# Weight loads of ranks 1 to 7 issued by SyncE, casts and low halves one slot sooner, in an FFN and mixture-of-experts kernel on one Trainium2 core

## What was changed

SyncE issues the loads of ranks 1 to 7 in its loop of slots: rank 1 whole at slot 1, the quarters of rank r at slots 8r - 11 to 8r - 8 of its loop (before: at slots 8r - 15 to 8r - 12 of ScalarE's loop). ScalarE's cast of rank r moves from its slot 8r - 3 to 8r - 4, VectorE's halves from its slots 8r - 2 and 8r - 1 to 8r - 3 and 8r - 2. TensorE's and GpSimd's programs are unchanged.

```diff
--- before.py
+++ after.py
@@ -685,9 +685,13 @@
                 store_z(sp, 0, part)
             sp.wait_ge(z_out[0], 48)
             sp.wait_ge(slots_done, 1)
-            of_rank = [sp.value_load(PERM[0:1, r:r + 1], min_val=0, max_val=E - 1) for r in range(1)]
+
+            def expert_of(r):
+                return sp.value_load(PERM[0:1, r:r + 1], min_val=0, max_val=E - 1)
+
+            first = expert_of(0)
             for k in range(KD):
-                load_expert(sp, 0, of_rank[0], k)
+                load_expert(sp, 0, first, k)
             sp.sem_inc(z_out[1], 1)
             sp.wait_ge(z_done, NG + SPLIT[1])
             store_z(sp, 1, 0)
@@ -696,6 +700,8 @@
             for half in halves:
                 sp.wait_ge(z_out[1], half)
                 sp.sem_inc(z_free, 1)
+
+            expert = [None]
 
             def rows_of(m, i, _):
 
@@ -708,6 +714,21 @@
                     for j, count in enumerate(counts):
                         sp.wait_ge(y_out[j], count)
                 sp.sem_inc(rows_free, 1)
+                if m == 1:
+                    sp.wait_ge(conv_done, 2 * NG)
+                    sp.wait_ge(tab_done, NK // CC)
+                    second = expert_of(1)
+                    for k in range(KD):
+                        load_expert(sp, 1, second, k)
+                r, k = (m + 11) // E, (m + 11) % E
+                if 2 <= r < E and k < KD:
+                    if k == 0:
+                        expert[0] = expert_of(r)
+                        if r == 2:
+                            sp.wait_ge(z_out[1], 49)
+                        if r >= E // 2:
+                            sp.wait_ge(wh_done, r - E // 2 + 1)
+                    load_expert(sp, r, expert[0], k)
 
             over_slots(rows_of)
 
@@ -1281,7 +1302,6 @@
             act.wait_ge(gates_in, 2)
             act.wait_ge(z_done, 2 * NG)
             store_z(nc.scalar, 1, 2)
-            of_rank = {}
 
             def z_high(m, i):
                 t = i % 2
@@ -1292,36 +1312,16 @@
 
             z_high(0, 0)
 
-            def load_rank(r, parts):
-
-                if r == 1:
-                    act.wait_ge(conv_done, 2 * NG)
-                    act.wait_ge(tab_done, NK // CC)
-                if r == 2:
-                    act.wait_ge(z_out[1], 49)
-                if r >= E // 2:
-                    act.wait_ge(wh_done, r - E // 2 + 1)
-                if r not in of_rank:
-                    act.wait_ge(slots_done, 1)
-                    of_rank[r] = nc.scalar.value_load(PERM[0:1, r:r + 1], min_val=0, max_val=E - 1)
-                for k in parts:
-                    load_expert(nc.scalar, r, of_rank[r], k)
-
             def slot(m, i, _):
                 if m + 1 < MT and m + 1 != LATE:
                     z_high(m + 1, (i + 1) % UN)
-                if (m + 3) % E == 0 and m + 3 < E * E:
-                    high((m + 3) // E)
+                if (m + 4) % E == 0 and m + 4 < E * E:
+                    high((m + 4) // E)
                 act.wait_ge(bank_read, m + 1)
                 act.wait_ge(gate_done, m + 1)
                 nc.scalar.activation(YS[i][:], YS[i][:], ACT.Copy, scale=SG2[i][:]).then_inc(ys_done, 1)
                 if m + 1 == LATE:
                     z_high(m + 1, (i + 1) % UN)
-                if m == 0:
-                    load_rank(1, range(KD))
-                r, k = (m + 15) // E, (m + 15) % E
-                if 2 <= r < E and k < KD:
-                    load_rank(r, [k])
 
             over_slots(slot)
 
@@ -1819,8 +1819,8 @@
             def slot(m, i, e):
                 if m + 1 < MT and m + 1 != LATE:
                     z_low(m + 1, (i + 1) % UN)
-                if (m + 2) % E < 2 and 0 < (m + 2) // E < E:
-                    low((m + 2) // E, KD // 2 * ((m + 2) % E), KD // 2 * ((m + 2) % E + 1))
+                if (m + 3) % E < 2 and 0 < (m + 3) // E < E:
+                    low((m + 3) // E, KD // 2 * ((m + 3) % E), KD // 2 * ((m + 3) % E + 1))
                 dve.wait_ge(exp_done, m + 1)
                 if m >= UN:
                     dve.wait_ge(y_out[i], 16 * (m // UN))
```

## What the kernel has to compute

```python
x = x + L0_ffn(L0_cond(x, ...), w1, w2, w3)        # x: 16 x 256 tokens of 512
t = causal depthwise convolution of x (16 taps)    # the z of the kernel
w, sel = top_k(t @ Wr, 2);  w = softmax(w)         # 2 of 8 experts for each token
gate = sum over k of w[k] * one_hot(sel[k], 8)
out = 0
for e in range(8):
    out = out + gate[..., e:e+1] * (t @ We[e] + be[e])   # We[e]: 512 x 512
x = x + out
```

## The kernel as it stood

| what | before |
|---|---|
| median of 3 runs | 801.9 us |
| the profiled execution | 800.26 us, span 798.4 us, granted clock 0.971 |
| PE, DVE, ACT, POOL busy, share of the span | 91%, 66%, 58%, 62% |
| 565 of the 568 matmuls x128 of ZH, L2186, in 540 to 790 us | 181.5 us busy, 17.7 us idle ahead of them |
| scale of YS by ScalarE, L1317, x71 | 51.4 us busy, 140.1 us idle ahead, for DVE YS L1829 140.0 |
| ZL by VectorE, L1811, x69 in 540 to 790 us | 47.7 us busy, 99.6 us idle ahead, for ACT ZH L1291 99.6 |
| WRAW from in_We, issued by ScalarE, x28 | 256.0 KB each, 6.3 us from issue to landing |
| BEB from in_be, issued by ScalarE, x7 | 5.7 us from issue to landing |

### One profiled run, no edit

One profiled execution on the slowest core, in us unless ns is written; L12 is line 12 of the kernel. 1 busy time (PEld: TensorE's weight loads), 2 busy tenths in 40 slices (PEclk: granted clock), 3 DMA queues, 4 the chain that ended last, 5 costly groups with the idle time before them and its releaser, 6 DMA issues.

```text
span 798.4 us, 13704 instructions
## 1 busy us (share of the span) xinstructions
PE 728.7 (91%) x3888; PEld 480.8 (60%) x3888; DVE 524.7 (66%) x787; ACT 459.7 (58%) x743; POOL 494.4 (62%) x761
## 2 busy tenths in 40 slices
PE   7188999999999999999999689987998999899994
PEld 3033455555555555655554579985777777778783
DVE  1798888888888888478866134883544554555542
ACT  2887877877877787478776223552443444344331
POOL 1386787787787777477742330025687777677873
PEclk9789999999999999899999898999999999999998
DMA  9997367778866666477677566688899999888882
GB/s 348 402 326 217 87 118 162 137 151 142 167 134 146 152 136 136 102 141 142 127 114 128 89 110 162 155 193 221 180 216 193 174 207 211 155 192 154 157 148 36
DMA packets 233259, 133.09 MB, mean 167 GB/s; under 512 B 181122, under 2 KB 197506, under 8 KB 232162
## 3 DMA queue, kind: packets, MB, share of 16 engines
q1 hardware_dynamic: 207618, 84.80, 45.8%
q0 software_dynamic: 15904, 35.48, 23.3%
q10 hardware_dynamic: 9664, 11.95, 5.6%
HBM read 75.49 MB, written 37.82 MB: 142 GB/s over the span
## 4 chain that ended last, share of the span: by engine, by line
PE 79%; DMA 5%; DVE 4%; SPq 3%; ACT 2%; issue 2%; POOL 2%; ACTq 1%; DVEq 0%; POOLq 0%
PE PS L2186 23%; PE PS L2002 13%; PE PS L1972 13%; PE PS L1989 13%; PE PS L2059 5%; PE PS L2026 3%; PE PS L2168 3%; SPq L564 2%; DMA stage<-in_w1T 2%; PE PS L2035 2%; PE PS L2017 2%; DMA X<-in_x 1%; DVE W L1648 1%; ACT JUNKW L981 1%; ACTq L441 1%
## 5 line engine op out<-in xcount | busy, mean ns | idle before, releaser
L2186 PE MATMUL PS<-W,ZH 128*128 x568 | 183.1, 403 | 17.7 <-DVE W L1648 10.3
L959 POOL DMA_INDIRECT out_x<-YS,IDS x71 | 115.0, 1619 | 46.9 <-issue 19.1
L1317 ACT ACTIVATE YS<-YS,SG 128x512 f32<-128x512 f32 x71 | 51.4, 724 | 140.1 <-DVE YS L1829 140.0
L950 POOL DMA_INDIRECT ZR<-z_scratch,IDG x71 | 71.9, 1013 | 90.9 <-DVE IDG L1780 61.5
L2186 PEld LDWEIGHTS PS<-W,ZH 128*128 128x128 f32 x568 | 102.4, 190 | 39.3 <-issue 21.3
L1972 PE MATMUL PS<-W,QyT 128*128 128x512 bf16 x512 | 124.4, 387 | 1.0 <-ACT QyT L1050 0.5
L1989 PE MATMUL PS<-W,QyT 128*128 128x512 bf16 x512 | 121.7, 381 | 2.9 <-DVE W L1360 2.0
L2002 PE MATMUL PS<-W,QT 128*128 128x512 bf16 x512 | 115.8, 379 | 0.0
L1811 DVE TENSOR_TENSOR ZL<-PS,ZH 128x512 fp32r<-128x512 f32 x71 | 49.1, 692 | 101.0 <-ACT ZH L1291 101.0
L2186 PE MATMUL PS<-W,ZL 128*128 x284 | 111.8, 394 | 0.0
L1078 ACT ACTIVATE SG<-PS,sm 128x1024 f32<-128x1024 f32 x64 | 71.3, 1114 | 57.1 <-PE PS L1972 56.8
(11 more groups left out here) (285 smaller groups left out, 1137.1 us busy)
## 6 DMA issues: line engine op xcount, KB each, us to landing
X<-in_x SPq DMA_DIRECT2D x8, 1024.0 KB, 7.4
out_x<-X SPq DMA_DIRECT2D x32, 256.0 KB, 2.5
ST<-out_x SPq DMA_DIRECT2D x28, 256.0 KB, 4.2
WRAW<-in_We ACTq DMA_DIRECT2D x28, 256.0 KB, 6.3
XR<-in_x SPq DMA_DIRECT2D x24, 256.0 KB, 4.3
stage<-in_w1T SPq DMA_DIRECT2D x4, 1024.0 KB, 15.2
stage<-in_w2T SPq DMA_DIRECT2D x4, 1024.0 KB, 11.9
stage<-in_w3T SPq DMA_DIRECT2D x4, 1024.0 KB, 18.0
```

Of the source, the lines that this page charges most:

```text
L950: pool.indirect_dma_start(ZR[m % UZ][:, 0:ZW].bitcast(I32), None, z_d, bass.IndirectOffsetOnAxis(IDG[:, m:m + 1].bitcast(U32), 0)) \
L959: pool.indirect_dma_start(x1_d, bass.IndirectOffsetOnAxis(IDS[:, m:m + 1].bitcast(U32), 0), YS[m % UN][:], None, bounds_check=TOK - 1, oob ...
L2186: x = nc.tensor.matmul(bank[i], zz[i % 2][:, k, :], W2[:, bass.ds(q, 1), part, k, :].rearrange("p o d -> p (o d)"), start=(k == 0 and n == ...
```

## Timing with the edit

New time over old: 0.9834, so faster.

| | before | after |
|---|---|---|
| median of the runs, us | 801.46 (4 runs, 799.78 to 803.04) | 788.21 (4 runs, 787.40 to 788.70) |
| ratio of after to before | | 0.9834, 95% interval 0.9811 to 0.9857 |
| the profiled execution, us; span | 800.26; 798.4 | 787.93; 786.2 |
| slot 1's first products to slot 69's | 543.99 to 782.44: 238.45 us | 544.35 to 770.18: 225.83 us |

The kernel is 13.25 us faster; in the profiled executions the span is 12.2 us shorter, and the slots from slot 1 on are 12.62 us shorter. The work ahead of the slots is the same, and slot 1 starts within 0.4 us of where it did.

The account below looks back on a forecast made before the run. TensorE was taken to set the pace, at 3.23 us a slot. Gains of 5.9 + 3.4 + 2.0 = 11.3 us, less some 0.3 us for slot 3's rows, gave 801.9 - 11.0 = 790.9 us, range 787 to 796.5 us.

Parts of the forecast that it names:

- the stall for the low half goes and a smaller one stays: TensorE at seven later ranks: 10.3 us wait for the second low half falls to 4.4 us; gain 5.9 us.
- What ScalarE's issues cost at five ranks: TensorE's wait for ZL behind ScalarE's load issues: five later ranks stall 0.68 us each; all 3.4 us go.
- What the loads of rank 1 cost after slot 0: Four issues take 2.81 us, TensorE's longest stall 2.1 us; about 2.0 us go, 2 us at slot 3 stay.
- the two parts add up: Gains from sooner halves (5.9 us) and from moved issues (3.4 and 2.0 us) were summed to 11.3 us.
- The way to the other side: Rank 1's weights land late, later slots shift 6 us, scatters are held back as much: 805 us; slower had chance 0.04.

## Review

### Why the prediction came out as it did

**Main cause.** A slot takes TensorE 3.19 us, from its first products to those of the next, where nothing holds it; what it takes beyond that, up to its first products, is its excess. Two engines were late with TensorE's operands, and the change took most of both delays away. The first was ScalarE, which issued weight loads between its scale of YS and its cast of ZH. In five slots it read the number of the expert there and issued the bias and a first quarter, so ZH started 1.91 to 2.36 us behind the start of the scale instead of 0.63, and TensorE came 0.85 to 1.30 us late; behind slot 0 it issued five DMAs, and slot 2 came 1.87 us later than after the change. A quarter issued alone cost TensorE at most 0.07 us. With only the issuing moved to SyncE the kernel took 792.31 us beside 799.36 us, 7.05 us less. The second was VectorE, which made the second low half in the last slot before its use: on top of the moved issuing, making cast and halves one slot sooner took the excess at the seven ranks' starts from 11.99 to 6.48 us. Together they are 12.62 us in the slots of the two traces; measured were 13.25 us, and 11.7 us in a second comparison.

**Where the time lands: right.** It was forecast at 790.9 us, within 787 to 796.5, and is 788.21 us. The sum fell 2.3 us short of the measured gain.

**That the stall for the low half goes and a smaller one stays: the mechanism right, the size of the gain in part luck.** The step was that the second half gets a slot of slack, so that the stall goes (10.3 us), but that two halves in consecutive slots still delay YS, the scale, ZH and so ZL, by 0.6 us a rank (4.4 us), and that 5.9 us are gained. The wait for the low half did go, and the wait for ZL at a rank's start is 0.39 to 0.44 us in the idle column. From slot to slot both sides are larger than the sum had them: the seven ranks cost 12.03 us before and 6.48 us after, and as the two errors, 1.7 and 2.1 us, point the same way, the gain of 5.55 us comes out near. Of the 0.91 us that stay at most ranks, 0.68 us lie in the rank's first slot, close to the 0.6 that was worked out; 0.23 us lie in the slot before, behind the first half, and the sum had nothing for them. With the low part made in quarters, the ranks at which no scatter was waited for had 0.11 to 0.34 us left, so what remains is VectorE's lateness and no fixed cost of a rank's start (cast and loads were two slots sooner there too).

**What ScalarE's issues cost at five ranks: the mechanism right, the size wrong.** The step was "Five later ranks stall 0.68 us each, 3.4 us". That took one idle figure of TensorE as the length of the stall, and one rank as the measure of all. The five idle figures are 0.73, 0.68, 0.62, 0.60 and 1.06 us, 3.7 in sum, and the slots themselves took 0.85 to 1.30 us more than 3.19, 4.95 in sum. Nearly all of it went, 4.91 us, so this term was 1.5 us too small, and it is most of what the sum lacked. The step also put the stall on the issue of loads as such. By the traces it was the reading of the expert's number, the bias and the first quarter in a row that made it, and the three later quarters of a rank, each issued alone, cost next to nothing.

**What the loads of rank 1 cost after slot 0: the mechanism right, the number from the wrong stall.** The step was that four issues after slot 0 make TensorE's longest stall, 2.1 us, of which about 2.0 us go, that the other 2 us at slot 3 stay, and that 0.3 us are lost to rows that are gathered no sooner. The stall of 2.06 us is the one at slot 3; the one behind the issues, at slot 2, is 1.71 us. From slot to slot, slot 2 came 1.87 us sooner and slot 3 another 0.11 us, so slot 1 to slot 3 fell from 10.63 to 8.65 us. That these 1.98 us meet the 2.0 is in part luck: the slot gave more than its idle figure. What was to stay did stay. TensorE does wait for gathered rows ahead of slot 3 now (1.05 us), but the 0.3 us were not lost: in all five traces in which SyncE issues, this stretch is 8.64 to 8.66 us, while the wait for ZL in it goes from 0.79 to 2.05 us.

**That the two parts add up: it was taken for granted, and they do only nearly.** With cast and halves moved and the issues left on ScalarE, the kernel gained 2.3 and 4.8 us in two comparisons. From slot 3 on its traces gain 4.6 and 4.1 us, where the same move gives 5.6 us once SyncE issues, and the excess at the ranks' starts is 7.51 us instead of 6.48. The moved weight cast shares its slot with an issue then, which puts ZH 0.15 us and the first half 0.17 us later.

**The way to the other side, rank 1's weights landing late: it did not come.** SyncE issued them from 545.86 us on, about 1.5 us later than ScalarE had, and the cast started at 557.98, right behind the ZH before it. TensorE's excess at rank 1 is 1.05 us, 0.15 more than at the others. Scatters waited 8.1 us for SyncE where they had waited 9.7, and VectorE never waited for one to land.

The Trainium skill bears on the first cause: DMA: Bandwidth & Descriptors, section "Issuing engines are not separate DMA queues", says that issuing on several engines saves only the time of the sequencer that issues. The traces agree: a quarter of the weights landed in 6.3 us before and 5.7 us after (5.3 to 6.0 in the other traces in which SyncE issues), and with SyncE issuing at the slot numbers that ScalarE had, the five stalls were gone all the same (0.02 us in sum), so what had held ZH back was time of ScalarE's sequencer: 0.55 to 0.65 us for nearly every quarter, 0.35 to 0.41 us for a bias, and the reading of the expert's number.

**Open.** Why VectorE waits for scatters to land when SyncE issues the loads four slots sooner (the time then was 789.58 us, with two such waits of 4.0 us together), since it does not where ScalarE issues at those slots; and what spreads the runs of the kernel with only cast and halves moved, from 794.21 to 800.12 us, of which slot 1 to slot 3 shows 1.4 us between its two traces (9.97 and 11.40 us, and 10.63 before).

### What to carry to other kernels

A DMA issue takes time on its engine's sequencer, though the page counts the engine as idle there. One issue of 0.55 us behind an activation of 0.73 us was all but hidden here; the reading of a register and two issues in a row were not, and the cast behind them, for which the bottleneck engine waits, came up to 1.7 us later. Put such a group on a sequencer that only waits. Making an operand a stage sooner removes the wait for that operand, but its work still delays what stands behind it in the same engine, so ask how much the loop has to spare in each slot, and spread the work by that. Size a stall by the distance between two recurring starts, not by the idle column, which here showed 3.7 of 4.95 us.

### What the runs showed of the hardware

A scatter or gather of GpSimd takes longer when it begins while VectorE runs a low half, which reads both of its inputs from SBUF. In the timeline of the kernel before:

```profile
594.28 0.98 POOL L950 DMA_INDIRECT ZR<-z_scratch,IDG  x1 [0.30 <-ACT YS L1317]
595.57 2.31 POOL L959 DMA_INDIRECT out_x<-YS,IDS  x1 [0.30 <-issue]
598.19 0.99 POOL L950 DMA_INDIRECT ZR<-z_scratch,IDG  x1 [0.30 <-issue]
599.48 2.27 POOL L959 DMA_INDIRECT out_x<-YS,IDS  x1 [0.30 <-issue]
```

Each of these two scatters begins some 0.4 us into a low half (the halves run from 595.21 and from 599.08, 1.22 us each). Of the 65 scatters between 560 and 782 us only four begin during a low half, and only these are long: 1.91 to 2.31 us, where the others take 1.55 to 1.59, also the ten during which a half begins. The half itself takes 1.21 to 1.22 us in every case. After the change it is a gather that meets the second half at most ranks, and it takes 1.66 us instead of 0.99:

```profile
589.77 0.99 POOL L971 DMA_INDIRECT ZR<-z_scratch,IDG  x1 [0.30 <-issue]
...
592.96 1.66 POOL L971 DMA_INDIRECT ZR<-z_scratch,IDG  x1 [0.30 <-DVE SG L1814]
```

The Trainium skill's page SBUF — State Buffer, section "Who interferes with whom", says that a VectorE instruction with two SBUF inputs contends with a GpSimd instruction that reads SBUF. The trace agrees where GpSimd comes second: 0.7 us are added to a scatter or gather that begins 0.4 us into such a half, and 0.3 us to the one that begins 0.76 us into it (1.91 us), so it waits for about what is left of the half. Where the half comes second, neither shows a wait.

TensorE's granted clock stood at 0.50 in 537 to 540 us of the trace before, which is the lower level, 1.2 of 2.4 GHz, after an idle stretch ahead of slot 0 (0.67 us busy of 3.00 from 534 to 537). After the change it was 0.69 in 537 to 540 us and 0.74 in 540 to 543 us, where before it was 0.96. Slot 0 took 5.37 to 6.55 us in the eight traces; how much of that is the clock was not taken apart, and the counts above begin at slot 1.
